# Four transformer layers on one core: work moved across the seams between layers, copies put in front of exponentials and maxima, one output projection in two halves

## The chip, the core and the metric

The kernel runs on one core of one Trainium2 chip. The metric is device time of one execution in microseconds, which was 3593.96 us before the change (median of three executions, 3590.92 to 3594.84). TensorE multiplies, ScalarE (ACT) computes exponentials and copies out of PSUM, VectorE (DVE) computes maxima, sums and normalisations, GpSimd (POOL) does a few element-wise operations, and SyncE (SP) issues the loads. The engines run side by side, each in its own order, and meet at semaphores.

## The reference

Input x is 4 rows of 512 tokens with 256 channels, float32 throughout. Four layers follow each other; all attention has 16 heads of 16 channels, except that of the router layer.

```python
def _attn(q, k, v):
    scale = 1.0 / math.sqrt(HEAD_DIM)
    scores = jnp.einsum('bqhd,bkhd->bhqk', q, k) * scale
    w = jax.nn.softmax(scores, axis=-1)
    out = jnp.einsum('bhqk,bkhd->bqhd', w, v)
...
    xn = _adaln(x, noise_emb, ln1_w, ln1_b)
    qkv = xn @ qkv_w.T
...
    sa = _attn(q, k, v) @ sa_out_w.T
    x = res + sa
...
    ca = _attn(q, k, v) @ ca_out_w.T
    x = res + ca
...
    h = jax.nn.gelu(xn @ ffn_w1.T + ffn_b1, approximate=False)
    x = res + (h @ ffn_w2.T + ffn_b2)
```

This is layer 0. Layer 2 is alike, with gates on its outputs. Layer 1 is a mixture of three experts behind an attention with one head. Layer 3 has self-attention in windows of 128 tokens, then a cross attention that keeps the 16 largest scores of each row (called the top layer below), then a gated feed-forward. Each layer needs modulations: small products of the conditioning vector (4 rows) with a weight matrix, that give scale, shift and gate of its layer norms and outputs.

## The kernel before, in words

x stays in SBUF for the whole run. The layers run one after the other, each row of x in turn or in phases. A scratch buffer `stk` holds a layer's modulation weights (`pw`) while it starts, and later queries, keys and values; `W` holds its weights, `BB` its row biases, `SV` its column biases. SP loads them: `pw` and the first part of `W` when the layer before has finished its last output projection (L474 to L480; for layer 2 `pw` waits until x is complete), then, when x is complete (`x_done`), `SV`, `BB` (L485, L486), the rest of `W` (L491) and the context `cx` (L500). All three of `pw`, `SV` and `BB` count on one semaphore, `loaded`, and TensorE's `prepare` (L1163) waits for all three. It then forms the modulations, two matmuls for each of 12, 14, 8 or 12 column blocks with 4 moving columns (L1170), and the gates per row (L1181, each waiting until VectorE has read the one before, L2140), and transposes the first normalised row (L1205). VectorE's `prepare` waits for the same loads before it computes that norm.

Layers 0 and 2 are "softmax streams": 8 phases (4 rows, self and cross attention) of 16 steps, two halves a step. In a half TensorE computes first scores for two heads (L1275), whose maxima VectorE takes (L2229), and, five steps later, second scores (L1298), whose exponentials ScalarE takes (L772); products with the values (L1312), transposes and, as filler at a fixed step c of phase p, the projections of the next phase and the output projection (L1388) and feed-forward of an earlier one. Each engine's order is written out by hand: exponentials or maxima of a half come first, then that half's filler. "Packed" phases 3, 4, 7 and 8 hold a feed-forward: its hidden matmuls (`up`, L1396) at c = 13 to 15, copied out of two PSUM banks by ScalarE (`up_out`, L825), one GELU over the whole hidden layer (L831) at c = 0 of the next phase, and its second matmuls (`down`, L1406) at c = 1, read by VectorE (`ffn_added`, L2315). Phase 8 has no more scores. After a row's last `ffn_added` comes `x_done`.

In the windowed layer TensorE goes through 16 blocks (4 rows by 4 head groups) with a prologue of 3 and an epilogue of 6 steps u; one step holds scores (L1681, L1686), maxima (L2457), exponentials (L968), products (L1713), transposed maxima (L1699) added to the queries (L2464), and the projections (L1741) of the next row at u modulo 4. `attended` (L1774) and `project_out` (L1785) of row b come at u = 4b + 8. The top layer then normalises row 0 (L2595 to L2610), projects queries, keys and values for it (L1884, L1905), and has row 1's norm applied ahead of its first tile, whose first operation on VectorE is a MAX8 (L2569). Its 256 tiles are scores (L1825) and 5 long VectorE operations each.

## Time and profile before

| | |
|---|---|
| median of 3 executions | 3593.96 us |
| the profiled execution | 3595.22 us, of which 3593.4 us is the span of the trace |
| mean granted TensorE clock | 0.924 of 2.4 GHz |
| layer 0, its stream and last feed-forward | 0 to 948 us |
| layer 1 | 948 to 1466 us |
| layer 2 | 1466 to 2401 us |
| windowed attention of layer 3 | 2401 to 2676 us |
| top layer and its feed-forward | 2676 to 3593 us |

Busy time of an engine is an average over stages with different limits; what a change is worth is read at its own place, from the idle time before an instruction and from what ended it. Of float32 matmuls the trace holds two records each. "Idle before" in brackets is the time in which the engine sat still before the instruction, with the instruction that released it.

### The profile page before, as it was taken

Reading aid. Unit: us, or ns where it says so; the run is one execution under the profiler, and the core shown is the slowest. Engines: PE = TensorE matmul, PEld = TensorE weight load, DVE = VectorE, ACT = ScalarE, POOL = GpSimd, SP = SyncE. Lnnn points to the kernel's source line nnn. Section 1 sums busy time; section 2 is a strip of 40 time slices with the busy share of each in tenths; the row PEclk is TensorE's granted clock in tenths of the full one; section 3 lists DMA queues with packets and bytes.
Section 4 is the critical chain, followed back from the end, with each engine's and each line's share of the span. In section 5 each row is a group of like instructions: output and inputs, shape, how many; then the busy total and the mean of one; then the engine's idle time right before and its main releaser. Section 6 shows DMA issues by size and latency. Waiting matters only on the chain.

```text
span 3593.4 us, 44733 instructions
## 1 busy us (share of the span) xinstructions
PE 3241.1 (90%) x16744; PEld 1636.4 (46%) x16744; DVE 1968.4 (55%) x4376; ACT 1557.9 (43%) x2634; POOL 582.5 (16%) x524
## 2 busy tenths in 40 slices
PE   7999898998799999799989899877779999999997
PEld 3344444433555555433434443345554544544444
DVE  3566454662112222356645366323338999998983
ACT  2555444553112111145553454413325767665562
POOL 2000000000000000000000000001004447455460
PEclk8999999998799999899999999978879999998798
DMA  2000000000200000200000000020000000000000
GB/s 97 4 9 1 1 1 6 1 1 1 107 6 6 6 0 9 78 1 7 7 1 1 3 4 1 1 108 1 1 1 12 1 7 1 7 1 7 1 1 12
DMA packets 11431, 46.76 MB, mean 13 GB/s; under 512 B 1376, under 2 KB 5728, under 8 KB 9568
## 3 DMA queue, kind: packets, MB, share of 16 engines
q1 hardware_dynamic: 10656, 42.00, 3.1%
q8 instruction: 126, 2.06, 0.2%
q0 software_dynamic: 576, 2.10, 0.2%
q14 instruction: 73, 0.60, 0.1%
HBM read 42.00 MB, written 2.10 MB: 12 GB/s over the span
## 4 chain that ended last, share of the span: by engine, by line
PE 79%; DVE 8%; ACT 7%; issue 3%; another core or an unknown queue 1%; POOL 1%; DMA 1%; SPq 0%; DVEq 0%; POOLq 0%; ACTq 0%
PE S L1298 14%; PE O L1312 7%; PE A L2031 6%; PE S L1825 5%; PE A L1275 3%; PE T L1832 3%; PE T L2041 3%; PE O L1837 3%; ACT pT L772 2%; PE S L1275 2%; PE T L1396 2%; PE T L1406 2%; PE T L1352 2%; PE A L1352 2%; PE A L1406 2%
## 5 line engine op out<-in xcount | busy, mean ns | idle before, releaser
L772 ACT ACTIVATE pT<-S 128x512 f32<-128x512 f32 x1024 | 558.2, 596 | 833.6 <-PE S L1298 832.0
L2229 DVE TENSOR_REDUCE negmax<-S 128x1 f32<-128x512 f32 x512 | 353.5, 690 | 639.5 <-PE A L1275 515.4
L622 POOL TENSOR_TENSOR pn<-probs 128x512 f32<-128x512 f32 x256 | 325.8, 1272 | 376.5 <-ACT probs L1038 360.8
L1298 PE MATMUL S<-W 32*128 32x512 f32 x1024 | 338.7, 653 | 40.0 <-ACT pT L772 39.0
L1298 PE MATMUL S<-stk 32*128 32x512 f32 x1024 | 337.4, 645 | 31.7 <-ACT pT L772 30.6
L2229 DVE TENSOR_REDUCE negmax<-A 128x1 f32<-128x512 f32 x512 | 348.7, 681 | 2.0 <-PE A L1275 1.9
L1275 PE MATMUL S<-stk 32*128 32x512 f32 x512 | 299.7, 666 | 7.2 <-DVE negmax L2229 6.4
L1275 PE MATMUL A<-stk 32*128 32x512 f32 x512 | 301.6, 670 | 0.0
L1275 PE MATMUL A<-W 32*128 32x512 f32 x512 | 290.1, 646 | 0.0
L1275 PE MATMUL S<-W 32*128 32x512 f32 x512 | 289.5, 645 | 0.6 <-DVE negmax L2229 0.5
L1045 ACT ACTIVATE pT<-T 128x512 f32<-128x512 f32 x256 | 152.7, 597 | 149.3 <-PE T L1832 146.9
L1832 PEld LDWEIGHTS T<-ident,pn 128*128 128x128 f32 x1024 | 116.1, 149 | 212.2 <-issue 149.4
L1038 ACT ACTIVATE probs<-tmp,nmax 128x512 f32<-128x512 f32 x256 | 184.2, 720 | 63.1 <-DVE tmp L2556 62.3
L2569 DVE MAX8 top<-S 128x8 f32<-128x512 f32 x256 | 175.7, 686 | 47.1 <-PE S L1825 45.9
L1298 PEld LDWEIGHTS S<-W 32*128 32x128 f32 x1024 | 109.1, 186 | 196.7 <-ACT pT L772 103.4
L1298 PEld LDWEIGHTS S<-stk 32*128 32x128 f32 x1024 | 109.1, 184 | 190.4 <-ACT pT L772 111.1
L548 POOL TENSOR_SCALAR rstd<-mv 128x4 f32<-128x4 f32 x37 | 8.5, 229 | 1084.8 <-DVE mv L2270 938.5
L1832 PE MATMUL T<-ident,pn 128*128 128x128 f32 x1024 | 181.2, 303 | 2.6 <-ACT pT L1045 2.6
L1033 ACT ACTIVATE probs<-S,nmax 128x512 f32<-128x512 f32 x256 | 175.5, 686 | 13.5 <-DVE nmax L2575 7.8
L2577 DVE MAX8 top<-tmp 128x8 f32<-128x512 f32 x256 | 177.9, 695 | 0.0
L1825 PE MATMUL S<-stk,W 32*128 32x512 f32 x256 | 163.1, 720 | 13.8 <-ACT probs L1033 13.2
L2574 DVE MATCH_REPLACE8 tmp<-top,S 128x512 f32<-128x512 f32 x256 | 174.4, 681 | 0.0
(395 smaller groups left out, 5822.0 us busy)
## 6 DMA issues: line engine op xcount, KB each, us to landing
W<-in_w SPq DMA_DIRECT2D x4, 2048.0 KB, 12.9
cx<-in_ctxT SPq DMA_DIRECT2D x12, 512.0 KB, 3.8
W<-in_w SPq DMA_DIRECT2D x1, 4358.0 KB, 14.7
W<-in_w SPq DMA_DIRECT2D x1, 3328.0 KB, 16.5
stk<-in_pw SPq DMA_DIRECT2D x2, 1536.0 KB, 6.6
W<-in_w SPq DMA_DIRECT2D x1, 3072.0 KB, 14.7
stk<-in_pw SPq DMA_DIRECT2D x1, 2304.0 KB, 9.1
x_all<-in_x SPq DMA_DIRECT2D x4, 512.0 KB, 14.3
```

Of the source, the lines that this page charges most:

```text
L622: pool.tensor_tensor(pn[:, i % 3, :], probs[:, i % 2, :], probs2[:, i % 2, :], ALU.subtract).then_inc(pn_ready.handle, 1)
L772: act.activation(hT[:, i % 8, :], S[i % 2][:, :], ACT.Exp, scale=QSC).then_inc(exp_ready.handle, 1)
L1038: act.activation(probs2[:, i % 2, :], rest[:, 1, i % 2, :], ACT.Exp, bias=nmax[:, c:c + 1], scale=QSC).then_inc(exp_ready.handle, 1)
L1275: mm(F[i % 2][:, :], q[rows(r), g, t * P:(t + 1) * P], k[rows(r), g, :], start=True, stop=True).then_inc(first_psum.handle, 1)
L1298: mm(S[i % 2][:, :], k[rows(r), g, t * P:(t + 1) * P], q[rows(r), g, :], start=True, stop=True).then_inc(second_psum.handle, 1)
L1312: x = mm(O[rows(r), :], vzs[p % 2][:, t, head(G * (gg % 4) + r), :], hT[:, (G * s + r) % 8, :], start=t == 0, stop=t == NT - 1)
L1825: mm(S[i % NS][:, :], q[rows(r), g, t * P:(t + 1) * P], k[rows(r), g // 2, :], start=True, stop=True).then_inc(scores_ready.handle, 1)
L1832: x = pe.transpose(T[0][:, k * P:(k + 1) * P], pn[:, j % 3, k * P:(k + 1) * P], ident[:, :])
L2031: x = mm(A[i % 2][:, :], W[:, o:o + P], comb[k], start=k == 0, stop=k == 3)
L2229: dve.tensor_reduce(negmax[:, gg % 2, t, row:row + 1], F[i % 2][:, :], AX.X, ALU.max, negate=True).then_inc(max_ready.handle, 1)
L2569: step.did(dve.max(tp[:, 0:8], s[:, :]))
L2577: step.did(dve.max(tp[:, 8:16], r1))
```

## The change

1. Loads: `pw` counts on a semaphore of its own, `pw_loaded`; for layer 2 it is loaded ahead of the first part of W, when the router layer's last products are done. 
2. TensorE: `modulations` becomes a function of its own. For layers 1 and 3 it is called inside the stream before, at u = STEPS + SPAN, between the last `up` and the first `down` of the last feed-forward; for layers 0 and 2 at the start of the layer, waiting only for `pw`. VectorE computes the first norm ahead of its wait for SV and BB. In layer 2 the gates of rows 0 and 1 are formed in two banks without waiting for VectorE.
3. Streams: in packed phases the copies `up_out` stand in front of the exponentials of the next half, on ScalarE; on VectorE the bias additions that read `down`'s banks stand in front of the maxima, apart from the rest of `ffn_added`. The output projection of packed phases is in two halves, at c = 8 and c = 9, as in other phases; what follows on VectorE moves by half a step.
4. Windowed layer to top layer: norm, queries, keys and values of the top layer's row 0 are computed in steps u = 12 to 19 of the windowed layer, and taken out of the top layer's start.

```diff
-        loaded = prog("loaded", [0] * 5, [3] * 4 + [0], unit=16)
+        pw_loaded = prog("pw_loaded", [0] * 5, [1] * 4 + [0], unit=16)
+        loaded = prog("loaded", [0] * 5, [2] * 4 + [0], unit=16)
...
+        def gate_bank(L, b, g):
+            return S[1 + (b % 2 if L == 2 else g // 512)]
...
@@ -471,9 +476,10 @@
                 if L == 2:
                     sp.wait_ge(pv_done.handle, pv_done.at(1, B - 1, KC))
+                sp.dma_start(stk[:, 0:pw], ins[f"pw{L}"]).then_inc(pw_loaded.handle, 16)
+                if L == 2:
                     sp.dma_start(W[:, 0:first], ins["w2"][:, 0:first]).then_inc(w_loaded.handle, 16)
                     sp.wait_ge(x_done.handle, x_done.at(1, B - 1, 1))
-                sp.dma_start(stk[:, 0:pw], ins[f"pw{L}"]).then_inc(loaded.handle, 16)
                 if L in (1, 3):
...
-                    if c == 14:
-                        if packed(p):
-                            up_out(FFN_AT[p], 0)
...
-                    if c == 15 and packed(p):
-                        up_out(FFN_AT[p], 4)
-                        up_out(FFN_AT[p], 5)
...
-                    if c == 15:
-                        if packed(p):
-                            up_out(FFN_AT[p], 6)
...
                 for u in range(-SPAN, STEPS + SPAN + 2):
                     p, c, s = u // SPAN, u % SPAN, u - AHEAD
                     for half in range(2):
+                        if packed(p) and c in (14, 15):
+                            for j in (4 * (c - 14) + 2 * half, 4 * (c - 14) + 2 * half + 1):
+                                up_out(FFN_AT[p], j)
                         if 0 <= s < STEPS:
...
@@ -994,6 +989,29 @@
                         x = act.activation(xnT[:, 1, to:to + hi - lo], X[1][:, lo:hi], ACT.Identity, bias=sh, scale=sc)
                     x.then_inc(xT_act.handle, 1)
+                def first_top_norm():
+                    act.wait_ge(xT_psum.handle, xT_psum.before(TOP, 1))
+                    sc, sh = shift_scale(TOP, 0, 1, 1)
+                    act.activation(xnT[:, 1, :], X[1][:, :], ACT.Identity, bias=sh, scale=sc).then_inc(xT_act.handle, 1)
+                def first_top_queries():
+                    for m in range(2):
...
@@ -1012,11 +1030,19 @@
                                 masked(b + 1, 1, k_psum, k_ready)
                             if c == 3 and b + 1 < B:
                                 values(b + 1)
+                            if u == BLOCKS - 1:
+                                first_top_queries()
+                            if u == BLOCKS + 2:
+                                first_top_keys()
+                            if u == BLOCKS + 3:
+                                first_top_values()
                         else:
                             if c == 0 and 0 <= b - 2 < B:
...
+                            if u == BLOCKS - 3:
+                                first_top_norm()
                             if c == 3 and b + 1 < B:
...
+                    if 1 <= p + 1 < B:
                         if c == 1:
...
-            def prepare(L):
-                pe.wait_ge(loaded.handle, loaded.before(L, 3))
+            def modulations(L):
+                pe.wait_ge(pw_loaded.handle, pw_loaded.before(L, 1))
                 cols = MOD[L] * P + GATE[L]
                 c = condT if L < 2 else condS
                 for m in range(MOD[L]):
@@ -1170,15 +1196,23 @@
                         x = mm(S[0][:, m * B:(m + 1) * B], stk[:, k * cols + m * P:k * cols + (m + 1) * P], c[:, k, :],
                                start=k == 0, stop=k == KC - 1)
                 x.then_inc(prep_psum.handle, 1)
...
                     pe.wait_ge(condB_ready.handle, condB_ready.before(L, 1))
                 for b in range(B if GATE[L] else 0):
-                    pe.wait_ge(prep_read.handle, prep_read.before(L, b + 1))
+                    if L == 2:
+                        if b >= 2:
+                            pe.wait_ge(prep_read.handle, prep_read.before(L, b))
+                    else:
+                        pe.wait_ge(prep_read.handle, prep_read.before(L, b + 1))
                     lo = MOD[L] * P
                     for g in range(0, GATE[L], 512):
                         g1_ = min(g + 512, GATE[L])
                         for k in range(KC):
-                            x = mm(S[1 + g // 512][:, 0:g1_ - g], condB[:, k, b, :],
+                            x = mm(gate_bank(L, b, g)[:, 0:g1_ - g], condB[:, k, b, :],
                                    stk[:, k * cols + lo + g:k * cols + lo + g1_], start=k == 0, stop=k == KC - 1)
                     x.then_inc(prep_psum.handle, 1)
@@ -1190,6 +1224,7 @@
                     x.then_inc(ropeT_psum, 1)
                     pe.wait_ge(ropeT_ready, 2)
...
+                    pe.wait_ge(loaded.handle, loaded.before(L, 2))
                     for n, name in enumerate(("qkv", "qkv2")):
                         for i in range(4):
...
-                            project_out(p - 1, 1)
-                    if c == 9 and p >= 1 and not packed(p):
+                    if c == 9 and p >= 1:
                         project_out(p - 1, 1)
                     if c == 12 and late_ln(p):
...
                                 max_rows(u // NT - 1)
+                            if u == STEPS + SPAN:
+                                pe.wait_ge(exp_ready.handle, exp_ready.before(L, G * STEPS))
+                                modulations(L + 1)
...
                         pe.wait_ge(q_ready.handle, q_ready.before(L, 4 * b + 12))
+                    elif b + 2 == B:
+                        pe.wait_ge(q_ready.handle, q_ready.before(TOP, 4))
                     else:
-                        pe.wait_ge(out_read.handle, out_read.before(L, 2 * b))
+                        pe.wait_ge(v_out.handle, v_out.before(TOP, 2))
...
+                def first_top_turn():
+                    pe.wait_ge(out_read.handle, out_read.before(L, 4))
+                    for t in range(NT):
+                        pe.wait_ge(xn_ready.handle, xn_ready.before(TOP, t + 1))
+                        for k in range(KC):
+                            x = pe.transpose(X[k][:, t * P:(t + 1) * P], xn[:, t, k * P:(k + 1) * P], ident[:, :])
+                    x.then_inc(xT_psum.handle, 1)
+                def first_top_project(name, src, psum):
...
+                    pe.wait_ge(w_rest.handle, w_rest.before(3, 1))
+                    pe.wait_ge(xT_dve.handle, xT_dve.before(TOP, 1))
+                    pe.wait_ge(xT_act.handle, xT_act.before(TOP, 1))
+                    first_top_project("q2", xnT, q_psum)
+                def first_top_keys():
+                    pe.wait_ge(out_read.handle, out_read.before(L, 6))
+                    pe.wait_ge(cx_loaded.handle, cx_loaded.at(TOP, 0, 1))
+                    first_top_project("k2", cxT, k_psum)
+                def first_top_values():
...
+                    pe.wait_ge(v_psum.handle, v_psum.before(TOP, 2))
+                    pe.nop().then_inc(cx_used.handle, 1)
                 pe.wait_ge(vz2_ready.handle, vz2_ready.before(L, 2))
...
                                 queries(b + 1)
+                            if u == BLOCKS - 3:
+                                first_top_turn()
                         else:
                             if c == 0 and 0 <= b - 2 < B:
...
                                 values(b + 1)
+                            if u == BLOCKS - 2:
+                                first_top_queries()
+                            if u == BLOCKS + 1:
+                                first_top_keys()
+                            if u == BLOCKS + 2:
...
+                    if 1 <= p + 1 < B:
                         if c == 0:
...
+                if L in (0, 2):
+                    modulations(L)
...
             def prepare(L):
-                dve.wait_ge(loaded.handle, loaded.before(L, 3))
                 if GATE[L]:
                     c = condT if L < 2 else condS
                     dve.tensor_copy(condB, c[:, :, :].rearrange("p k (b o) -> p k b o", o=1).to_broadcast([P, KC, B, P])).then_inc(condB_ready.handle, 1)
                 ln_stats(lambda t: x_all[:, t, :])
                 ln_apply(L, None, 1, lambda t: x_all[:, t, :])
+                dve.wait_ge(loaded.handle, loaded.before(L, 2))
                 dve.wait_ge(prep_psum.handle, prep_psum.before(L, 1))
                 step.did(dve.tensor_tensor(mod[:, 0:B, 0:MOD[L]], S[0][:, 0:MOD[L] * B].rearrange("p (m b) -> p b m", b=B),
...
+                def ffn_read_out(f, t):
+                    r, o = res[:, t % 2, :], BCOLS[L]["m2"]
                     dve.wait_ge(ffn_psum.handle, ffn_psum.at(L, f, t + 1))
                     dve.tensor_tensor(r, X[t % 2][:, 0:C], BB[:, o:o + C], ALU.add).then_inc(ffn_read.handle, 1)
+                def ffn_added(f, t):
+                    x, r, o = x_all[:, f * NT + t, :], res[:, t % 2, :], BCOLS[L]["m2"]
                     dve.wait_ge(ffn_read.handle, ffn_read.at(L, f, t + 1))
                     if L:
                         step.did(dve.tensor_tensor(r, r, gates[:, f, C:2 * C], ALU.mult))
...
                         projected(p - 1, 0)
+                    if c == 10 and p >= 1:
+                        projected(p - 1, 1)
+                    if c == 11 and late_ln(p):
+                        spread()
                     if packed(p):
...
                         if c == 12 and L == 0 and n < NP:
                             roped(n, q_sin, q_roped, 2, 0)
                             roped(n, q_sin, q_roped, 2, 1)
                     else:
-                        if c == 10 and p >= 1:
-                            projected(p - 1, 1)
-                        if c == 11 and late_ln(p):
-                            spread()
                         if c == 15 and n < NP:
                             if early_ln(L, n):
                                 spread()
...
                             sines(n, k_turn, k_cos, k_sin, 0, c - 4)
+                    if c == 10 and late_ln(p):
+                        stats(late_source(p))
                     if packed(p):
-                        if c == 9:
-                            projected(p - 1, 1)
-                        if c == 10 and late_ln(p):
-                            spread()
                         if c == 11 and L == 0 and n < NP:
...
                     else:
-                        if c == 10 and late_ln(p):
-                            stats(late_source(p))
...
                     for half in range(2):
+                        if packed(p - 1) and (c, half) in ((1, 1), (2, 0)):
+                            for t in ((0, 1) if half else (2, 3)):
+                                ffn_read_out(FFN_AT[p - 1], t)
...
+                def first_top_applied():
+                    dve.wait_ge(rstd_ready.handle, rstd_ready.before(TOP, 1))
+                    for t in range(NT):
+                        dve.tensor_scalar(xn[:, t, :], x_all[:, t, :], mv[:, t, 0:1], rstd[:, 1, t:t + 1], ALU.subtract, ALU.mult).then_inc(xn_ready.handle, 1)
...
                             if c == 0 and 1 <= b + 1 < B:
                                 stats(b + 1)
+                            if u == BLOCKS - 4:
...
                             if c == 0 and 1 <= b + 1 < B:
                                 applied(b + 1)
+                            if u == BLOCKS - 4:
+                                first_top_applied()
...
                             ffn_added(p - 1, (c - 57) // 2)
-                    if 0 <= p + 1 < B and c == 1:
+                    if 1 <= p + 1 < B and c == 1:
                         turned_out(query_ln(p + 1), p + 1, 1)
-                    if 0 <= p + 2 < B:
+                    if 1 <= p + 2 < B:
                         if c == 60:
```

## Rows read from the trace of the kernel before

**Rows 1.** The page's parts 1 and 4: busy time; the chain that ended last.
```profile
PE 3241.1 (90%) x16744; PEld 1636.4 (46%) x16744; DVE 1968.4 (55%) x4376; ACT 1557.9 (43%) x2634; POOL 582.5 (16%) x524
PE 79%; DVE 8%; ACT 7%; issue 3%; another core or an unknown queue 1%; POOL 1%; DMA 1%; SPq 0%; DVEq 0%; POOLq 0%; ACTq 0%
```

**Rows 2.** Windows: stretch, length, busy per engine, granted clock, DMA share, GB/s.
```profile
948.00:973.00 25.00, 18.09 (x80) 17.29 (x80) 5.41 (x20) 0.62 (x1) 1.27 (x2) 0.56 0.58 226
...
2620.00:2640.00 20.00, 15.85 (x208) 12.80 (x208) 7.06 (x14) 3.75 (x7) 0.00 (x0) 0.51 0.01 2
```

**Rows 3.** Chain in order of time (start, length, what), pieces at the layers' starts.
```profile
12.07 10.37 PE S L1170 x48
...
952.71 12.12 PE S L1170 x56
...
1466.37 9.51 DMA BB<-in_bb
1475.93 7.00 PE S L1170 x32
...
1495.56 1.89 PE O L1196 x16
...
2407.84 10.41 PE S L1170 x48
```

**Rows 4.** DMA issues of the starts of layers 0, 1 and 3: KB, us to landing.
```profile
stk<-in_pw SPq DMA_DIRECT2D x1, 1536.0 KB, 7.2
...
cx<-in_ctxT SPq DMA_DIRECT2D x1, 512.0 KB, 15.2
...
BB<-in_bb SPq DMA_DIRECT2D x1, 1536.0 KB, 6.6
```

**Rows 5.** Timeline: last feed-forward of layers 0 and 2, and layer 1's context load.
```profile
931.31 5.12 PE L1406 MATMUL T<-W,hid 128*128 128x256 f32 x16 [5.71 <-ACT hid L831]
936.26 3.62 PE L1406 MATMUL A<-W,hid 128*128 128x256 f32 x16
...
949.42 38.18 SPq L500 DMA_DIRECT2D cx<-in_ctxT  x2
...
2382.16 6.71 PE L1406 MATMUL T<-W,hid 128*128 128x256 f32 x16 [5.71 <-ACT hid L831]
```

**Rows 6.** Groups of instructions: busy, mean ns, idle before and releasers, whole run.
```profile
L1396 PE MATMUL T<-probs,W 128*128 128x512 f32 x128 | 66.4, 643 | 18.4 <-ACT hid L825 16.4 <-DVE probs L2283 1.9
L1406 PE MATMUL T<-W,hid 128*128 128x256 f32 x256 | 65.8, 415 | 18.4 <-ACT hid L831 11.4 <-DVE res L2315 6.9
```

**Rows 7.** Timeline of phase 3 of layer 0: a hidden matmul with its wait.
```profile
405.52 1.98 PE L1396 MATMUL T<-probs,W 128*128 128x512 f32 x4 [1.15 <-ACT hid L825]
```

**Rows 8.** Chain, phase 3 of layer 0, between c = 9 and c = 10.
```profile
366.41 0.61 ACT pT L772
```

**Rows 9.** Timeline of VectorE, windowed layer, blocks 11 to 14.
```profile
2588.46 0.69 DVE L2464 TENSOR_TENSOR stk<-stk,T 128x512 f32<-128x512 f32 x1 [0.22 <-PE T L1699]
...
2600.99 0.69 DVE L2464 TENSOR_TENSOR stk<-stk,T 128x512 f32<-128x512 f32 x1 [1.03 <-PE T L1699]
...
2625.89 0.69 DVE L2464 TENSOR_TENSOR hid<-hid,T 128x512 f32<-128x512 f32 x1 [1.56 <-PE T L1699]
...
2636.43 0.69 DVE L2464 TENSOR_TENSOR hid<-hid,T 128x512 f32<-128x512 f32 x1 [1.56 <-PE T L1699]
```

**Rows 10.** Timeline of VectorE: from the windowed layer's end to the first tile.
```profile
2676.24 1.41 DVE L2595 BATCH_NORM_STATS2 st<-x_all 128x6 f32<-128x256 f32 x4 [0.20 <-DVE x_all L2518]
...
2699.95 1.38 DVE L2604 TENSOR_SCALAR xn<-x_all,mv,rstd 128x256 f32<-128x256 f32 x4 [15.22 <-POOL rstd L550]
2701.24 0.70 DVE L2569 MAX8 top<-S 128x8 f32<-128x512 f32 x1
```

**Rows 11.** Chain at the same place: attended(3), and four full-clock projection matmul records.
```profile
2666.06 0.33 PE T L1774
...
2689.51 1.72 PE T L1884 x4
```

67 lines of the change are left out of this document (46 added, 21 removed).

## The prediction

> **What bounds the kernel.** I read the page's shares first, then the chain of waits, then the windows, and last the timeline at each place that the change touches. TensorE is busy for 3241 of 3593 us and carries 79% of the chain, VectorE 8%, ScalarE 7% [rows 1]. So an edit helps where TensorE stands still, or where the chain has left it. The trace shows four kinds of such places. At the start of each layer the chain goes from a load through small modulation matmuls at half clock: 10.37, 12.12, 7.00 and 10.41 us [rows 3], the second at a granted clock of 0.56 [rows 2]. In the last feed-forward of a stream TensorE waits 5.71 us for the GELU [rows 5]. In packed phases it waits for ScalarE's copies of the hidden layer, 16.4 us in all, and for VectorE's reads, 6.9 us [rows 6]. Between windowed and top layer, 25 us pass from the last addition to x to the first tile [rows 10]. From there the tiles are VectorE's own work, and nothing later absorbs time gained ahead of them.
>
> The forecast is added up on the profiled execution: 3595.22 us, of which 3593.4 is span, and 1.26 above the median.
>
> **Start of layer 0.** The modulations began at 12.07, after BB. Now they wait for pw alone. Its load is issued at 2.3 (the row gives 7.2 us to landing [rows 4]), so they can begin at 9.6: gain 2.4. VectorE's norm is ready long before either.
>
> **Seam 0 to 1.** The 12.12 us of modulations [rows 3] leave the path behind x_done, so the router could begin 11.7 us earlier (0.4 is kept for the wait and the read that remain). What is late next is the context load: it is issued at 949.42, behind the rest of W, and lands 15.2 us later, at 964.6 [rows 4, 5]. The router's matmuls began at 973.39 and need it. So only 8.7 us are gained. Against that stands what the modulations cost where they go. They fill the 5.71 us of the GELU wait [rows 5]. At the low clock the 56 records take 12.1, so 6.4 stick out. At the full clock I price one at 1.89/16 = 0.118 us, the one-column matmuls of [rows 3], so 6.6, and 0.9 sticks out. TensorE comes from dense work at the full clock, and 12 us of such matmuls did not raise the clock in [rows 2], so I expect it to fall underway and take the middle, 3.6. The first `down` matmuls then start at the low clock. They took 5.12 where the next 16 took 3.45 start to start, and in layer 2 they took 6.71 [rows 5]. I add 0.6 (0 to 1.6). The bias additions now come in pairs, which puts one addition more, 0.46, behind the last read. Sum: 8.7 - 3.6 - 0.6 - 0.5 = 4.0 (1 to 9).
>
> The Trainium skill ("TensorE: Matmul & The Clock Gate", LDWEIGHTS) says that a weight load takes its columns over 1.2 GHz, whatever the array's clock. By that, an estimate, 56 loads of 128 columns would take 6.0 us in either state and stick out by 0.3. The trace has them at 12.1 at the low clock, so the measurement decides, and the sum uses the middle. By the page it would be 3.3 us better here.
>
> **Seam 1 to 2.** pw (1536 KB) is out of the way, so BB's 1408 KB land about 6.3 us after their issue at 1466.4 instead of 9.51 [rows 3], an estimate from layer 3's 6.6 for 1536 KB [rows 4]: at 1472.7. Meanwhile TensorE, free since 1465.1, has done 32 modulation records (3.8 to 7.0 us) and the first gates (2.0 to 3.75). After BB there remain the read of the modulations, gate reads of 0.7, and two further gates of 2.0 (or 3.75 cold), then the bias matmuls of 1.89. These end at 1479.8 at best and 1483.7 at worst. Before, they ended at 1497.45 [rows 3]. Gain 13.7 to 17.6, I take 16.0. W's rest and the context are needed a phase or more later, so their loads stay hidden.
>
> **Seam 2 to 3.** The 10.41 us [rows 3] leave the path behind x_done, since BB's 6.6 us still stand there and the norm fits beside them. In the GELU wait of 5.71 the 48 records take 5.7 to 10.4, so 0 to 4.7 stick out, I take 2.3. The `down` matmuls already start at the low clock (6.71), so nothing is added there. Paired additions with a gate cost 0.9. Sum: 10.4 - 2.3 - 0.9 = 7.2 (4.8 to 9.5). The context lands 15 us after issue too, but the windowed layer doesn't use it.
>
> **Streams.** In packed phases 3, 4 and 7 of both layers the second to fourth pair of hidden matmuls waits 0.80, 1.15 [rows 7] and 0.80 us for a copy that stands behind two exponentials: 6 x 2.75 = 16.5, the 16.4 of [rows 6]. With copies first, a bank is copied while TensorE works on the other, and the copy is over before the scores of the half are, so the exponentials aren't held up. All 16.4 go. ScalarE also reaches the GELU about 0.35 sooner, since the last two copies no longer lie between exponentials: 6 x 0.35 = 2.1. VectorE's reads ahead of the maxima remove 4 waits of 1.74, the 6.9 us of [rows 6]. With the output projection split, 1.7 us of matmuls move from c = 8 to c = 9 and cover one wait of about 0.65 for an exponential [rows 8], in 6 phases. But in phases 3 and 4 the queries at c = 10 must now wait until VectorE has taken two maxima (0.7 each) and read the second half. I put that wait at up to 1.1, of which the matmuls before it hide some, so the split gives 0.4 in 4 phases and 0.65 in 2: 2.9 (-3 to 5). Next late is TensorE's own work. Streams: 16.4 + 2.1 + 6.9 + 2.9 = 28.3 (20 to 31).
>
> **Windowed to top layer.** From the last addition to x, which ends 0.2 ahead of 2676.24 [rows 10], VectorE now only needs the statistics of row 1 (1.8), GpSimd's 1.6 and the norm (1.4): 5 us with the semaphores, so the first tile could begin at 2681.2 instead of 2701.24 [rows 10]. That is 20 us, if the work put into steps 12 to 19 were free. It is not. Step 12: VectorE gets 3.2 us, half of it behind the maxima, 1.5 (0 to 3.2). Step 13: TensorE's transposes wait until VectorE has read both halves of row 1's output, in front of the second half's scores, 2.0 (0 to 3). Step 14: eight query matmuls; block 11, which has such a projection, lasted 12.5 us (2588.46 to 2600.99), block 14 without one 10.5 [rows 9], so 2.0 (0 to 7). Step 15: ScalarE gets four copies of 0.7 where it mostly waits, 0. Steps 17 to 19: the keys take two pieces of 1.72 [rows 11], the values as much, with two copies between. `attended(3)`, at 2666.06 [rows 11], must wait for the values' copies: by my count 4.5 (0 to 8). Sum: 20 - 10 = 10 (1 to 17). These steps run at a clock of 0.51 now [rows 2]; the added matmuls may raise it, which is why I do not go lower.
>
> **Total.** 2.4 + 4.0 + 16.0 + 7.2 + 28.3 + 10.0 = 67.9. 3595.2 - 67.9 - 1.3 = 3526.0.
>
> **The rivals.**
> - *The clock stays up.* If the modulations behind the last hidden matmuls keep the full clock, 0.9 sticks out in layer 0 and nothing in layer 2, and `down` starts fast (1.7 and 3.3 us better than now [rows 5]). Against 4.2 and 2.3 lost in my sum this is 5.0 + 5.6 = 10.6 better: 3515. For it: dense work goes before. Against it: 12 us of the same matmuls in a row stay at 0.56 [rows 2]. Chance 0.12. The Trainium skill (same page, "What's actually happening") says that TensorE's activity opens the clock gate and idleness closes it. If these matmuls count as activity, it speaks for this case.
> - *The windowed layer's tail stretches by as much as the start of the top layer saves.* Each wait in [rows 9] is a chain of TensorE, VectorE and ScalarE with no slack, and all upper prices together are above 20. Gain 0: 3536. Chance 0.14.
> - *The streams give it back.* The copies' wait only changes into one for exponentials, or the queries behind the split wait for the read in full. Then 28 becomes 10: 3544. Against it: the copy has 1.7 us of the other bank's matmuls as cover. Chance 0.08.
> - *Slower.* In the streams TensorE's clock is near full. If instructions in front of exponentials and maxima hold the scores back in small gaps, as between 2620 and 2640 where TensorE is 79% busy at 0.51 [rows 2], the clock falls. One us at half clock loses half a us, so 150 us, 25 in each packed phase, eat the 68 and 7 more. It decides from a stream whose mean clock falls by 0.05: 3601 or more. Against it: each packed phase loses waits. Chance 0.02.
> - *The forecast* has 0.64.
>
> **Range and chances.** The bounds of the terms added up give 43 to 87 us of gain; not all will lie at one end. I take 3509 to 3544, which holds the forecast, the second and nearly all of the first and third rival. About 0.2% (7 us) is what a measurement of this kernel tells from no change. Faster by more has 0.97, within it 0.01, slower 0.02.
>
> **What the new profile would show.** L1396 without idle time from L825, and L1406's from L2315 gone: streams right. Modulation records directly behind L1396 in the last feed-forward, their length between 6.6 and 12.1, and how long TensorE idles before L1406: my middle price. The router's first matmul released by the context's DMA at about 17 us behind x_done: the cap at the first seam. The bias matmuls of layer 2 ending 15 us behind x_done. From the windowed layer's last addition to the first MAX8 5 us, and block distances in steps 12 to 15 longer by 1.5 to 2. A first tile not earlier than 2701 minus the gains ahead of it would make the tail rival right.

## The result and the profile after

The changed kernel took 3494.18 us (median, 3490.72 to 3494.95) beside 3594.4 for the kernel before: ratio 0.9721, 95% interval 0.9704 to 0.9738. The gain is 100 us where 67.9 were forecast, and the time lies 15 us below the range. The profiled execution has a span of 3493.1 us at a mean granted clock of 0.934 (0.924 before). The experiments were run later, on four chips, where the kernel before took 3592.43, 3593.16, 3592.41 and 3591.51 us and the changed kernel was not run again. So a difference of 2 or 3 us between two medians settles nothing by itself; it counts where the traces show it at its own place.

Both traces have the same landmarks: the GELUs, the first matmul of a layer, the first MAX8. The difference between them, read from landmark to landmark, says where the 100 us lie. Starts are in us, before and after.

| stretch, up to | before | after | gained in it | forecast |
|---|---|---|---|---|
| start of layer 0, norm's transposes | 25.49 | 23.77 | 1.7 | 2.4 |
| layer 0's stream, fourth GELU | 927.64 | 912.39 | 13.5 | 14.2 |
| seam 0 to 1, router's first matmul | 973.39 | 951.83 | 6.3 | 4.0 |
| layer 1 and seam 1 to 2, first projection of layer 2 | 1500.23 | 1461.70 | 17.0 | 16.0 |
| layer 2's stream, fourth GELU | 2378.49 | 2312.15 | 27.8 | 14.2 |
| seam 2 to 3, first gates | 2418.85 | 2341.30 | 11.2 | 7.2 |
| windowed layer and the top layer's first tile | 2701.24 | 2603.19 | 20.5 | 10.0 |
| top layer, end | 3589.28 | 3488.93 | 2.3 | 0 |

Four rows carry the miss: layer 2's stream (13.6), the windowed layer's tail (10.5), and two seams (2.3 and 4.0). The last row's 2.3 us are no finding: from the first MAX8 on the kernel before takes 888.0 us and e9, whose top layer is the same, 881.2; the changed kernel takes 885.7 and e6, whose top layer is the same, 882.5.

The page, shares of busy time and chain, answers to [rows 1]:
```profile
PE 3195.0 (91%) x16744; PEld 1607.6 (46%) x16744; DVE 1966.4 (56%) x4376; ACT 1563.4 (45%) x2634; POOL 581.8 (17%) x524
PE 81%; DVE 8%; ACT 5%; issue 3%; another core or an unknown queue 1%; POOL 1%; DMA 1%; SPq 0%; DVEq 0%; POOLq 0%; ACTq 0%
```
TensorE has as many instructions as before and is busy 46 us less: no record left it, they ran at a higher clock. More than half of these 46 us lie in the two large rows of the miss. In layer 0's stream, which came out nearly as forecast, TensorE is busy as long as before (829.5 and 829.7 us, with 21 modulation records more). In layer 2's stream it is busy 13.0 us less, again with 21 records more, and in the windowed layer 12.8 less; the rest is 18.2 at the seams, layer 1 with them, and 2.3 in the top layer. My sum counted the clock at the seams and, but for a bound on the tail's cost, nowhere else. The windows of layer 2's stream and of the windowed layer, before and after (length, busy time of PE, PEld, DVE, ACT and POOL, granted clock, DMA share, GB/s):
```profile
1500.23:2378.49 878.26, 810.75 (x4216) 352.26 (x4216) 468.24 (x887) 397.00 (x690) 39.35 (x46) 0.95 0.02 8
2418.85:2701.24 282.39, 211.40 (x2020) 147.69 (x2020) 106.57 (x226) 81.92 (x146) 20.98 (x22) 0.81 0.01 3
```
```profile
1461.70:2312.15 850.45, 797.77 (x4237) 349.65 (x4237) 467.48 (x887) 399.59 (x691) 39.32 (x46) 0.96 0.02 8
2341.30:2603.19 261.89, 198.58 (x2018) 138.64 (x2019) 106.38 (x227) 81.54 (x146) 20.96 (x22) 0.85 0.04 14
```

The groups that answer to [rows 6] (L1431 are the hidden matmuls, L1441 the second ones):
```profile
L1441 PE MATMUL T<-W,hid 128*128 128x256 f32 x256 | 67.8, 424 | 0.4 <-ACT hid L837 0.4
...
L1431 PE MATMUL T<-probs,W 128*128 128x512 f32 x128 | 65.8, 638 | 1.9 <-DVE probs L2372 1.9
```
The 16.4 us behind ScalarE's copies and the 6.9 behind VectorE's reads are gone, and of the 11.4 behind the GELU 0.4 are left.

The chain at the seams and the tail (start, length, what), for [rows 3, 10]:
```profile
910.36 6.72 PE S L1196 x56
917.07 6.34 PE T L1441 x16
...
936.77 15.01 DMA cx<-in_ctxT
...
951.83 3.78 PE A L2094 x4
...
1443.26 5.09 PE S L1196 x32
1448.35 8.67 PE S L1215 x16
1457.03 1.89 PE O L1231 x16
...
2333.91 6.80 DMA BB<-in_bb
...
2597.60 0.82 DVE x_all L2620
...
2598.49 1.42 DVE st L2703 x4
...
2603.28 0.62 DVE top L2677
```
The 56 modulation records stand behind the hidden matmuls and take 0.12 us each. The context load is the router's releaser at the first seam, the load of the bias row stands alone at the third, and from the last addition to the first tile pass 5 us.

The timeline of the third seam, for [rows 5]: the 48 records fit into the GELU wait and TensorE even stands 0.44 us behind them.
```profile
2309.95 5.43 PE L1196 MATMUL S<-condS,stk 128*128 128x4 f32 x48
2315.82 5.09 PE L1441 MATMUL T<-W,hid 128*128 128x256 f32 x16 [0.44 <-ACT hid L837]
```

### The profile page after: what moved, and what is told of

Read it like the earlier page. It is cut to its first block, busy times and chain, and to the rows that moved or that the text cites. A ratio compares the mean times of both kernels' runs of the same rounds, so it can differ in the third digit from the quotient of the medians.

```text
span 3493.1 us, 44734 instructions
## 1 busy us (share of the span) xinstructions
PE 3195.0 (91%) x16744; PEld 1607.6 (46%) x16744; DVE 1966.4 (56%) x4376; ACT 1563.4 (45%) x2634; POOL 581.8 (17%) x524
## 4 chain that ended last, share of the span: by engine, by line
PE 81%; DVE 8%; ACT 5%; issue 3%; another core or an unknown queue 1%; POOL 1%; DMA 1%; SPq 0%; DVEq 0%; POOLq 0%; ACTq 0%
PE S L1333 15%; PE O L1347 7%; PE A L2118 6%; PE S L1912 6%; PE A L1310 3%; PE T L1919 3%; PE T L2128 3%; PE O L1924 3%; PE T L1441 2%; PE S L1310 2%; PE T L1387 2%; PE T L1431 2%; ACT pT L778 2%; PE A L1387 2%; PE A L1431 2%
## 5 line engine op out<-in xcount | busy, mean ns | idle before, releaser
L2318 DVE TENSOR_REDUCE negmax<-S 128x1 f32<-128x512 f32 x512 | 353.1, 690 | 557.6 <-PE A L1310 435.8
L2318 DVE TENSOR_REDUCE negmax<-A 128x1 f32<-128x512 f32 x512 | 348.5, 681 | 0.5 <-PE A L1310 0.3
L1059 ACT ACTIVATE probs<-S,nmax 128x512 f32<-128x512 f32 x256 | 175.4, 685 | 20.9 <-DVE nmax L2683 15.1
## 6 DMA issues: line engine op xcount, KB each, us to landing
W<-in_w SPq DMA_DIRECT2D x1, 4358.0 KB, 14.5
W<-in_w SPq DMA_DIRECT2D x1, 3072.0 KB, 13.6
```

Of the source, the lines that this page charges most:

```text
L2318: dve.tensor_reduce(negmax[:, gg % 2, t, row:row + 1], F[i % 2][:, :], AX.X, ALU.max, negate=True).then_inc(max_ready.handle, 1)
```

## Experiments: the streams, part by part

In what follows times are medians, "landmark" means a start in the profiled execution, and every kernel is the changed one with the edit named, if nothing else is said.

**e1_copies_behind.**
```
-    if packed(p) and c in (14, 15):              # ahead of the exponentials
-        for j in (...): up_out(FFN_AT[p], j)
+    # first_half / second_half, behind them
+    if c == 14: up_out(f, 0); up_out(f, 1)  ...
```


> The changed kernel with ScalarE's hidden-layer copies of the packed phases put back behind the exponentials; all else as changed. Theory A (the forecast's term, the same in both stream layers): 2.75 us of waits and 0.35 us of a later GELU return in each of six feed-forwards, 18.5 us in all, 9.3 in each stream: about 3513. Theory B (the miss of 13 us in layer 2's stream sits here, by a clock that falls in the waits): layer 2's stream loses clearly more than layer 0's, 15 or more against 9, and the time is about 3519. From the two traces, the instants of the hidden matmuls and GELUs of each feed-forward tell which.


3514.64 us, 20.5 lost. Up to the fourth GELU layer 0 loses 10.3 us, of which 0.5 lay ahead of the stream, and layer 2, from its first projection on, 10.2. Theory A holds: the copies are worth the same in both layers, 2 us more in all than the forecast's 18.5.

**e2_reads_behind.**
```
-    if packed(p - 1) and (c, half) in ((1, 1), (2, 0)):   # ahead of the maxima
-        for t in (...): ffn_read_out(FFN_AT[p - 1], t)
     def ffn_added(f, t):
+        ffn_read_out(f, t)
```


> The changed kernel with VectorE's reads of the second feed-forward matmuls put back behind the maxima, each followed at once by its gate and its addition. Theory A (the forecast's term): four waits of 1.74 us return, 7 us, about the same in layer 0 and in layer 2: 3501. Theory B: in layer 2 each addition has a gate multiplication in front of it, the piece of VectorE behind the maxima is longer, the next maxima come late and TensorE stands still and falls to half clock for some us: 4 us more in each of three feed-forwards of layer 2, none in layer 0: about 3511, with matmuls at half clock behind each such place.


3515.86 us, 21.7 lost, three times the forecast's 6.9. Layer 0 loses 5.7 up to its fourth GELU, layer 2 loses 10.6 up to its third and 6.2 in the last phase. Theory B is nearer. (The profiled execution lies 8.8 above this median; its excess is in the top layer.)

**e2b_reads_behind_no_gate.**
```
-    if L: step.did(dve.tensor_tensor(r, r, gates[...], ALU.mult))
+    if False: ...
```


> The kernel e2_reads_behind without the gate multiplication on the feed-forward output of the gated stream layer (that part of the computation is left out). e2_reads_behind lost 5.7 us in layer 0's stream and 16.9 us in layer 2's. Theory A (the 11 us more in layer 2 are the gates: four multiplications of about 0.45 us behind the maxima per feed-forward, and what the standing TensorE loses in clock behind them): layer 2's stream is then 8 us or more shorter than in e2_reads_behind, at about 3507. Theory B (they are the clock alone, whatever VectorE does there): less than 3 us change, 3513 to 3516.


3509.43 us; this kernel leaves the gate multiplication out, so its output is not the layer's. Layer 2 now loses 6.0 up to its third GELU where e2_reads_behind lost 10.6, and layer 0's code is the same in both. So the four gate multiplications per feed-forward are 4.6 us of it, and the 6.0 left are as much as layer 0 loses. In all the time fell by 6.4, between the two theories: the last phase, 4.6 us, did not come back. (The changed kernel was not run without its gates, so the split between gates and reads is read off the kernels with the reads behind alone.)

**e9_before_reads_ahead.** The same part alone, in the kernel before:
```
+    if packed(p - 1) and (c, half) in ((1, 1), (2, 0)):
+        for t in (...): ffn_read_out(FFN_AT[p - 1], t)
     def ffn_added(f, t):
-        (wait for the matmuls, read them out)
```


> The kernel before with one part of the change alone: VectorE's reads of the second feed-forward matmuls stand ahead of the maxima, in pairs. Taken away from the changed kernel (e2_reads_behind) the same part cost 5.7 us in layer 0's stream and 10.6 in layer 2's up to its third GELU, where the forecast had 3.5 for each. Theory A (the part is worth that much by itself, since it frees the maxima from two or three operations of VectorE each and not only TensorE from a late read): 5 to 6 us in layer 0, 9 to 11 in layer 2 up to its third GELU, about 3578. Theory B (it is worth that only together with the copies and the split): 7 us in all, as the forecast had it: 3586.


3581.35 us beside 3592.41, 11 gained (ratio 0.9971, 0.9961 to 0.9981), between the theories: layer 2 is as Theory A has it, layer 0 is not. By the landmarks layer 0 gained 3.7 from its first GELU to its fourth, as the forecast had it, and layer 2 10.1 from its first projection to its third GELU. So alone, too, the part is worth more than twice as much in the gated layer. (The profiled execution lies 6.2 below this median; 6.9 us of its gain are in the top layer, which the edit does not touch.)

Where the gated layer pays for the reads behind is seen in the chain of the kernel before, layer 2, behind a packed feed-forward:
```profile
1905.26 1.29 DVE negmax L2229 x2
1906.55 0.34 DVE res L2315
...
1906.91 0.43 DVE res L2318
...
1908.29 0.44 DVE res L2318
...
1909.25 0.61 DVE negmax L2229
...
1909.90 0.78 PE S L1275
...
1912.57 1.86 PE O L1312 x8
```
and at the same step of the changed kernel:
```profile
1860.91 1.00 PE O L1347 x8
```
Between two pairs of maxima stand a read, a gate (L2318) and an addition, twice: 2.7 us. The first scores wait for the maximum behind them (negmax), not for a read, so this cost was filed under no group of [rows 6]; and TensorE, having stood, does the products in 1.86 us where they take 1.00.

**e3_projection_whole.**
```
     if c == 8 and p >= 1:
         project_out(p - 1, 0)
+        if packed(p): project_out(p - 1, 1)
-    if c == 9 and p >= 1:
+    if c == 9 and p >= 1 and not packed(p):
     ...                                          # VectorE's part moved back with it
```


> The changed kernel with both halves of the attention output projection in one step again, in the packed phases. Theory A (the forecast's term): 2.9 us return: 3497. Theory B: the split had a larger share in layer 2's 13 us than the forecast gave it: 6 us or more, mostly in layer 2. Theory C: the split is worth nothing, since the queries behind it wait: within 1 us of 3494.


3499.52 us, 5.3 lost. Layer 0: 0.1 us. Layer 2: 2.1 up to the third GELU, then 5.0 in the last phase. Of these, 3.2 have come up before TensorE reaches the projection, and in this phase there are no scores between the projection's two halves, so TensorE's order is the same in both kernels. In the changed kernel:
```profile
2271.92 1.61 PE L1333 MATMUL S<-W 32*128 32x512 f32 x4 [0.68 <-ACT pT L778]
2273.46 1.07 PE L1347 MATMUL O<-pT,stk 128*32 128x512 f32 x8
...
2276.75 1.06 PE L1347 MATMUL O<-pT,stk 128*32 128x512 f32 x8 [1.17 <-ACT pT L778]
```
and in e3_projection_whole:
```profile
2273.11 1.79 PE L1333 MATMUL S<-W 32*128 32x512 f32 x4 [0.68 <-ACT pT L778]
2274.83 1.94 PE L1347 MATMUL O<-pT,stk 128*32 128x512 f32 x8
...
2279.94 1.93 PE L1347 MATMUL O<-pT,stk 128*32 128x512 f32 x8 [1.17 <-ACT pT L778]
```
The waits in brackets are the same to 0.01 us, the clock is not. From the third to the fourth GELU of layer 2 the changed kernel takes 75.5 us; so do e1, e4, e5, e6, e8 and e10 within 0.1. The kernel before, e9, e2, e2b and e3 take 80.1 to 81.7. These 5 us came with the change, but no part of it owns them: two parts lose them when taken away alone (e2, e3), and the full change with matmuls for nobody in its waits takes 79.4 (f1), 76.2 (g1) or 81.6 (g2). Why the clock is granted in the one and not in the other stays open: the waits don't tell them apart.

Up to the third GELU the parts add up: 10.2 + 10.6 + 2.1 = 22.9 in layer 2, where the two traces differ by 22.5; in layer 0, counted from the norm's transposes too, 9.8 + 5.9 + 0.6 = 16.3, where they differ by 13.5.

## Experiments: the windowed layer's tail

**e4_tail_undone.**
```
-    if u == BLOCKS - 4: stats(0) ... first_top_applied()
-    if u == BLOCKS - 3: first_top_turn() ... first_top_norm()
-    if u == BLOCKS - 2: first_top_queries()      # keys, values at + 1, + 2
-    if 1 <= p + 1 < B: ...                       # top layer's filler
+    if 0 <= p + 1 < B: ...
```


> The changed kernel with the first row of the top layer computed behind the windowed layer again (norm, transposes, queries, keys and values of batch row 0 at the layer's start). Theory A: the inserted work was free, so the whole 20.5 us of shorter seam return and the windowed layer itself is not shorter: 3514 to 3515. Theory B (the forecast's): the inserted work costs 10 us inside the windowed layer, so steps 12 to 19 become 10 us shorter in this kernel and only 10 us are lost in all: 3504. The distance from the windowed layer's start to its last addition tells it: 234.0 us in the changed kernel by either; 234 here by A, 224 by B.


3515.08 us, 20.9 lost, and 21.6 by the first MAX8. The windowed layer is not shorter without the inserted work: its last addition comes 2.4 us later than the changed kernel's, of which 1.1 lay ahead of the layer. So the inserted work cost nothing. The remaining 1.3 us say no more than that: from its first gates to its last addition the layer takes 257.0 us in the changed kernel, 258.3 in e4, and 257.2 in the kernel before and 256.3 in e9, which don't have the work either.

**e5_tail_undone_extra_matmuls.** On top of e4, TensorE alone gets that work, for nobody:
```
+    if u == BLOCKS - 3: extra_turn()             # 8 transposes
+    if u == BLOCKS - 2: extra_project("q2")      # 4 matmuls 128x512
+    if u == BLOCKS + 1: extra_project("k2")
+    if u == BLOCKS + 2: extra_values()           # 8 matmuls 128x256
```


> The kernel e4_tail_undone (top layer's first row computed at its own start) with matmuls added into free banks of the windowed layer's last steps, of the size and at the places of the changed kernel's transposes, query, key and value projections; nobody reads them. Nothing is computed twice that counts, and VectorE and ScalarE get no work from them. Theory A (the added matmuls of TensorE were free because they lift its granted clock, 0.50 over 22 us in e4_tail_undone where the changed kernel has 0.92): the stretch behind them runs near full clock, the last addition comes 0 to 10 us sooner than 2600 and the kernel ends at 3506 to 3515, although it does more. Theory B (they were free because TensorE had slack there, whatever the clock): the clock of these 22 us stays at 0.5 and the time at 3515 or a few us above, up to 3525.


3508.55 us: 6.5 below e4, with more matmuls. The same 22 us in windows, for the changed kernel, e4 and e5:
```profile
2544.00:2566.00 22.00, 17.35 (x272) 12.90 (x272) 11.69 (x21) 10.23 (x18) 0.00 (x0) 0.92 0.01 1
```
```profile
2545.00:2567.00 22.00, 16.90 (x214) 13.58 (x216) 8.58 (x17) 5.32 (x10) 0.00 (x0) 0.50 0.01 1
```
```profile
2544.00:2566.00 22.00, 17.38 (x265) 12.88 (x264) 9.59 (x18) 6.89 (x13) 0.00 (x0) 0.83 0.01 1
```
At the low clock TensorE fills these 22 us with 214 records, at the high one with 265 or 272. Theory A holds for the clock: with the added matmuls the steps behind them run at 0.83, where they had 0.50 in e4 and 0.51 in [rows 2], and the added work costs no time. The gain in time is smaller than the medians say. Of the 6.5 us, the profiled executions show 3.9: 0.5 ahead of the layer, 2.1 up to the first MAX8 and 1.3 behind it. Only the 2.1 lie where matmuls were added, and the two kernels' intervals overlap (0.9748 to 0.9781 and 0.9772 to 0.9809).

## Experiments: the seams

**e6_modulations_twice.**
```
-    modulations(L + 1)
+    for i in range(2): modulations(L + 1, i)
```


> The changed kernel with the modulation matmuls of the next layer issued twice in a row in the wait for the GELU (the same into the same bank). The first pass took 6.72 us at the first seam, 0.12 each. Theory A (small matmuls behind dense work keep the full clock): the second pass also takes 0.12 each and nothing hides it: 6.7 us at the first seam and 5.8 at the third, and the second feed-forward matmuls start at full clock: 3506.7. Theory B (the forecast's: the clock falls underway, the first pass only ended before it): the later matmuls take 0.216 each, the seams become 10 to 12 us longer, and the second feed-forward matmuls start at half clock: 3515 or more.


3514.16 us, 20 lost: Theory B, a little short of its 3515. The first seam is 11.0 us longer and the third 9.9. The timeline and the windows at the first seam:
```profile
910.63 18.87 PE L1196 MATMUL S<-condT,stk 128*128 128x4 f32 x112
```
```profile
909.00:913.00 4.00, 4.00 (x27) 3.04 (x26) 0.00 (x0) 2.83 (x4) 0.00 (x0) 1.00 0.02 4
913.00:917.00 4.00, 4.00 (x35) 4.00 (x34) 0.00 (x0) 3.44 (x1) 0.00 (x0) 0.89 0.00 0
917.00:921.00 4.00, 4.00 (x20) 4.00 (x21) 0.00 (x0) 0.00 (x0) 0.00 (x0) 0.50 0.00 0
```
18.87 less the 6.72 that 56 take in the changed kernel is 12.15 for the second 56, the 12.12 of [rows 3]. The clock does fall under these small matmuls though TensorE is busy without a gap; in the changed kernel it fell among the last of them, so that `down` paid (6.34 us, with 3.45 at full clock) and the modulations hardly did.

**e8_context_first.**
```
+    if L == 1: (wait; dma_start(cxT, ins["ctxT"][0:KC]...))
     sp.dma_start(W[:, first:...], ins[f"w{L}"][...])
-    with sp.Fori(0, B) as b:
+    with sp.Fori(int(L == 1), B) as b:
```


> The changed kernel with the first context load of the routed layer issued ahead of the rest of its weights on the same queue. In the changed kernel TensorE waits 3.74 us for that load, which takes 15.01 us behind the weights. Theory A (the load behind the weights is the cap at the first seam, and only it): the load lands some 8 us sooner, the router's first matmuls start behind the norm's transposes and their read, 2.5 to 3.7 us sooner, and the rest of the weights are still in time: 3491. Theory B (the later weights become the wait instead): within 1 us of 3494, with a wait of TensorE for the weights' load.


3491.77 us, 2.4 below the changed kernel, which the medians alone can't show. The trace can: the router's first matmul is now released by the norm:
```profile
952.74 3.78 PE L2097 MATMUL A<-xnT,W 128*128 128x512 f32 x4 [1.12 <-DVE xnT L2279]
```
From the fourth GELU to it pass 36.8 us where the changed kernel has 39.4: the context load was the cap, and the norm, the next one, is ready 2.6 us sooner.

**e10_seam12_load_late.**
```
     if L == 2:
         (w2, wait for x_done)
+    sp.dma_start(stk[:, 0:pw], ins[f"pw{L}"])    # was ahead of these
```


> The changed kernel with layer 2's modulation and gate weights (1536 KB) loaded behind layer 1's last addition again, ahead of the bias row. Theory A (the forecast's term at this seam came from the load order): the modulations wait some 7 us for their load, the bias row lands 3 us later, and the start of layer 2 comes 5 to 9 us later, 3499 to 3503. Theory B (it came from the gates in two banks, the load hides behind the norm): less than 2 us.


3503.77 us, 9.6 lost. The chain:
```profile
1444.50 6.34 DMA stk<-in_pw
...
1450.88 6.99 PE S L1196 x32
...
1457.87 9.73 PE S L1215 x16
```
The first projection of layer 2 comes 11.4 us later, 1.4 of it from layer 0: 10.0, a little above Theory A's 9. So 10 of the 16.8 us at this seam (the 17.0 of the table hold 0.2 of layer 1) are the load order: 6.34 of waiting and, behind the standstill, 1.9 more for the same 32 modulation records, 1.1 for the gates and 0.8 for the norm's transposes. No wait for the bias row is on this chain.

## Experiments: the clock as a cause of its own

If the clock carries a large part of the gain, filling TensorE's waits with matmuls that nobody reads must make the changed kernel faster.

**f1_fill_gelu_waits.**
```
+    if c == 0 and packed(p - 1) and u < STEPS + SPAN:
+        pe.wait_ge(hid_ready.handle, hid_ready.at(L, FFN_AT[p - 1], NH))
+        for i in range(10): mm(X[i % 2][:, :], w(L, "w1", ...), xnF[L][:, 0, :], ...)
```


> The changed kernel with ten extra matmuls (128x512, 0.43 us each at full clock, into a free bank, read by nobody) in each of the six waits of 4.8 to 5.0 us in which TensorE stands while ScalarE is in the GELU. In the changed kernel the scores behind such a wait take 2.4 us for four pairs where they take 1.2 at full clock, the products 1.94 for 1.07, and the first second-layer matmuls run slow as well. Theory A (the clock falls because TensorE stands, and more work keeps it up): these run at full clock, 2.5 to 4 us less in each of six places, 3470 to 3479. Theory B (the time behind these waits is not TensorE's): within 3 us of 3494.


3493.48 us, no change. That is Theory B's number, but not its reason. A matmul has two records, so each took 0.86 us and not 0.43: the ten overran the wait by 3.9 us. At the first wait the clock stayed full (1.00 from 417 to 426 us), and what it gave was eaten.

**g1_fill_gelu_waits_5** and **g2_fill_gelu_waits_3**: `range(5)` and `range(3)`.


> The changed kernel with five extra matmuls (128x512, 0.86 us each as f1_fill_gelu_waits showed) in each of the six waits for the GELU. Theory A (the clock behind the wait is the cost, and the overrun of 3.9 us in six places ate the gain in f1): the scores behind the waits start on time and at full clock, 2.5 to 4 us less in each of six places than in the changed kernel: 3470 to 3480. Theory B (the clock regained behind a wait is lost at another place, since the waits for exponentials and copies that follow lower it anyway): 3485 or more.

> As g1_fill_gelu_waits_5 with three matmuls, 2.6 us of the 4.8 to 5.0. Theory A (a standstill of 2.2 us keeps the clock, as the waits of about 1 us in the streams mostly do): the same time as g1. Theory B (it does not): between g1 and the changed kernel, 3480 to 3494, with the scores behind the waits at half clock in some places.


g1 took 3479.72 us (ratio to before 0.9690, 0.9676 to 0.9703), 14.5 below the changed kernel, or 11.6 if each is taken less its own kernel before: Theory A. g2 took 3489.02, its Theory B; its 5.2 us below the changed kernel, 2.3 by the other count, are not clear of noise. The first wait in the changed kernel, in g1 and in g2, with the products that follow:
```profile
422.91 1.22 PE L1310 MATMUL S<-stk 32*128 32x512 f32 x1
...
425.31 1.94 PE L1347 MATMUL O<-pT,stk 128*32 128x512 f32 x8
```
```profile
425.37 0.66 PE L1333 MATMUL S<-W 32*128 32x512 f32 x1 [0.29 <-ACT pT L778]
...
426.82 1.07 PE L1347 MATMUL O<-pT,stk 128*32 128x512 f32 x8
```
```profile
422.14 0.66 PE L1333 MATMUL S<-W 32*128 32x512 f32 x1 [2.00 <-ACT pT L778]
...
424.02 1.94 PE L1347 MATMUL O<-pT,stk 128*32 128x512 f32 x8
```
In g1 the products take 1.07 us instead of 1.94. In g2, with 2.0 us of standstill left, the clock fell all the same by the products. The largest gain of g1 is the last phase of layer 0, 70.7 us between its last two GELUs for 80.1 in the changed kernel. It is not as even as the expected 2.5 to 4 in each of six places: from one GELU to the next layer 0 gains 3.7, 2.2 and 9.4 us, layer 2 gains 1.6 and 2.9 and loses 0.7. (The profiled executions of g1 and g3 are their fastest, 5.0 and 5.4 below the medians.)

**f2_fill_all** and **g3_fill_all_sized**: with the context load of e8 and, at the norm of the last feed-forward and behind the last `down`,
```
+    for i in range(12 if p >= NP else 0): mm(O[:, :], ident[:, :], hid[:, 0, :], ...)   # g3: 6
+    for i in range(20 if L else 15): mm(O[:, :], ident[:, :], hid[:, 0, :], ...)        # g3: 10, 7
```


> The kernel f1_fill_gelu_waits with the context load of e8_context_first, and with extra matmuls of the same size in three more kinds of waits: twelve where the last feed-forward of a stream waits for its norm (5.7 us), fifteen behind layer 0's last matmuls (7.3 us), twenty behind layer 2's (10.0 us). Theory A: the transposes, the first hidden matmuls, the gates and the first projections behind them run at full clock instead of half: 1 to 3 us in each stream, 3 to 5 at the first seam, 2 at the third, on top of f1 and of the 2.5 of e8_context_first: 3458 to 3468. Theory B: the extra matmuls get in the way of the norm's transposes (each place has 0.5 to 1 us of room) and give back what the clock gives: as f1 less 2.5.

> g1_fill_gelu_waits_5 with the context load of e8_context_first and with six extra matmuls (5.2 us) in the wait of 5.7 us for the norm of a stream's last feed-forward, seven (6.0 us) behind layer 0's last matmuls, where TensorE stands 7.3 us, and ten (8.6 us) behind layer 2's, where it stands 10.0. f2_fill_all had twice as many and lost 10 us. Theory A: the transposes, hidden matmuls, gates and first projections behind them run at full clock, 2 us in each stream, 3 to 5 at the first seam and 2 at the third: 8 to 12 us below g1. Theory B: the extra matmuls stand in the way of work that would have come sooner: not below g1 less the 2.5 us of the context load.


f2 took 3504.36 us, 10 slower than the changed kernel, by the same slip of a factor of two, and near neither of its theories. g3 took 3472.04 us, ratio 0.9669 (0.9656 to 0.9682): 22 below the changed kernel, 119 below the kernel before, the best of all, and clear of the changed kernel's interval. It is 7.7 below g1, just short of Theory A's 8 and well past Theory B's 2.5, but not where Theory A put it. Between the last two GELUs layer 0 takes 68.5 us and layer 2 69.2, for 70.7 and 76.2 in g1. The matmuls at the seams brought nothing: the first seam takes 37.4 us, where e8 with the context load alone has 36.8, and the third 32.0, where g1 has 29.3. There the modulation records take 8.47 and 7.76 us (6.88 and 5.43 in the changed kernel), since the clock falls earlier among them; and at the first seam only the first two of four gates run at full clock.

## Why the prediction missed

- *Start of layer 0, seam 1 to 2, the copies, the tail's own chain*: the rows read were the right ones. 1.7 for 2.4, 16.8 for 16.0, 20.5 for 18.5 (e1), and 5 us from the last addition to the first tile, as said.
- *"VectorE's reads ahead of the maxima remove 4 waits of 1.74, the 6.9 us of [rows 6]."* This is the step that failed in the streams. Taken away, the part cost 5.7 in layer 0 and 10.6 up to the third GELU of layer 2, 16.3 in all. The group named only the waits of TensorE's second matmuls. What reads, gates and additions did to the maxima stood in the chain, and layer 2's gates are 4.6 us of it. The equal split over the two layers was wrong for the same reason.
- *The split*, 2.9 forecast: 0.1 in layer 0, 2.1 in layer 2. The last phase of layer 2 gave another 5.3 at a higher clock, which no step had. Its cause is open (e3), and as f1 and g2 lose it again, it is luck as far as the runs show.
- *"Windowed to top layer ... Sum: 20 - 10 = 10."* This is the step that failed in the tail. The 20 were right, the 10 were not: the inserted work was priced at 10 and cost nothing. I priced the inserted work step by step at the low clock and used the possibility that "the added matmuls may raise it" only to bound the sum. They did raise it, from about 0.5 to 0.92 over 22 us (e4, e5).
- *The seams*: "I expect it to fall underway and take the middle, 3.6". The clock did fall under the modulations (e6), but at their end: 1.1 us stuck out, and `down` lost 1.2 instead of 0.6. That is 1.9 of the 2.3 us at the first seam. At the third nothing stuck out and `down` began sooner at the higher clock (5.09 for 6.71): 2.3 + 1.6 = 3.9 of the 4.0. The first rival, clock up, had 5.6 better there and 5.0 at the first seam. It was right that nothing sticks out at the third, but `down` took 5.09 and not 3.45; at the first seam it was less than half right.
- *The rival "slower"* was the only one that let the clock of a whole stream move, but with the wrong sign: the change took waits away, and the clock of layer 2's stream rose from 0.95 to 0.96.

The Trainium skill's formula for a weight load ("TensorE: Matmul & The Clock Gate", LDWEIGHTS) is its columns over 1.2 GHz, and the prediction took it to hold at either clock. The runs show 0.113 us a record at full clock (48 in 5.43) and 0.216 at the low one (56 in 12.12), so the measurement decides, and here the formula came near only because the clock was up.

## To carry to other kernels

Price a removed wait twice: the wait, and the work behind it that ran at the low clock because of it; the busy time of TensorE at equal instruction counts tells the second share. Where TensorE stands for an engine that cannot be hurried, work that fits into the wait cost nothing in the windowed layer's tail (e5) and paid in the streams (g1), even as work for nobody; at the seams it brought nothing (g3). Measure the duration of one instruction for it, not of one record. And where one engine's operations stand between others of its queue, look at who waits for the next of them, not only at who waits for the ones you move.

## What the runs showed of the hardware

- While TensorE ran 128x4 matmuls without a gap, its granted clock fell from 1.00 to 0.50 (2.4 to 1.2 GHz, e6); under the ten 128x512 matmuls of f1's first wait it stayed at 1.00. The Trainium skill ("TensorE: Matmul & The Clock Gate", What's actually happening) says that the default is the low clock and that activity releases it. The fill of g1 agrees with that, whose products ran at full clock; the fall in e6 came without any idle time.
- Equal work behind equal waits (to 0.01 us) took 1.07 or 1.94 us for eight records of products. Such differences are 5 us in layer 2's last phase, and 7 in layer 1 and the seam behind it, whose code is the same in f1 and in the changed kernel (502.7 us for 509.9).
- Extra matmuls that nobody reads made g3 19.7 us faster than e8_context_first. In e5 they lifted the clock of a 22 us stretch from 0.50 to 0.83, for some 2 us.
